# Head mixing of a gated state-space layer: three single projection banks used in turn and one output bank

### What does this kernel compute?

```python
proj = x @ W_in.T
val, gate, Bp, Cp, dt = split(proj)            # Bp, Cp: 32 heads x 128
ld = softplus(dt + dt_bias) * -exp(A_log)
# per head, over the sequence (the chunked scan of the reference gives the same):
CB = einsum("bln,bmn->blm", C, B)              # 256 x 256
M  = CB * exp(cum[l] - cum[m])   where m <= l, else 0
Y  = M @ val + D * val
...
x = x + (Y * silu(gate)) @ W_out.T
x = x + ffn(layernorm(x))                      # eight experts, a later stage
```

### What was edited?

The projection banks become three single banks, and block b of unit t goes to bank (2t + b) mod 3. TensorE waits before each block for the bank to be free; the copies and subtractions go block by block. One output bank is left in place of two, so the evacuation of a finished group must end before the next group's first values matmul; both of its parts move to the step with t % 4 == 2, the first ahead of the low part of block 0, the second between the blocks. One PSUM bank of the eight is unused.

```diff
@@ -505,9 +505,10 @@
         bc = [sc.sb(f"bc{k}", [P, 2, 2, BLK], F32R) for k in range(2)]
         m_h = [sc.sb(f"m_h{k}", [P, 2, LW], F32R) for k in range(2)]
         m_l = [sc.sb(f"m_l{k}", [P, 2, LW], F32R) for k in range(2)]
-        ps_p = [ctx.enter_context(nc.psum_tensor(f"mix_ps_p{k}", [P, 2, BLK], F32)) for k in range(2)]
+        PB = 3
+        ps_p = [sc.bank(f"ps_p{k}") for k in range(PB)]
         ps_c = ctx.enter_context(nc.psum_tensor("mix_ps_c", [P, 2, BLK], F32))
-        ps_y = [sc.bank(f"ps_y{k}") for k in range(2)]
+        ps_y = sc.bank("ps_y")
         small_in, zeroed = sc.sem("small_in"), sc.sem("zeroed")
         w_in = [sc.sem(f"w_in{j}") for j in range(GH)]
         cum_in = [sc.sem(f"cum_in{k}") for k in range(3)]
@@ -621,19 +622,19 @@
 
             def project(t):
                 i, g, q, j = place(t)
-
                 if q == 0:
                     pe.wait_ge(w_lo, g * GH + j + 1)
                 cols = slice(q * BLK, (q + 1) * BLK)
                 for b in range(2):
+                    at_least(pe, bl_done, 2 * t + b - PB + 1)
                     for kt in range(KT):
-                        last = three_passes(pe, ps_p[t % 2][:, b, :], w_h[j][:, kt, b * N:(b + 1) * N],
+                        last = three_passes(pe, ps_p[(2 * t + b) % PB][:], w_h[j][:, kt, b * N:(b + 1) * N],
                                             w_l[j][:, kt, b * N:(b + 1) * N], xh[:, kt, cols], xl[:, kt, cols],
                                             kt == 0, kt == KT - 1)
-                last.then_inc(p_done, 1)
+                    last.then_inc(p_done, 1)
 
             def scores(t):
-                pe.wait_ge(bl_done, t + 1)
+                pe.wait_ge(bl_done, 2 * t + 2)
                 for s in range(2):
                     at_least(pe, ml_done, 2 * (t - 1) + s + 1)
                     for c in range(CPS):
@@ -650,15 +651,15 @@
 
                 if j == 0:
                     pe.wait_ge(vp_done, i + 1)
-                    at_least(pe, y_evac, i - 1)
+                    at_least(pe, y_evac, i)
                 for s in range(2):
                     for c in range(CPS):
                         seen = slice(s * SEQ + c * P, (s + 1) * SEQ)
                         mine = slice(c * SEQ, c * SEQ + SEQ - c * P)
-                        pe.matmul(ps_y[o][:, seen], vp[o][:, s * CPS + c, j, :, :].rearrange("p h q -> p (h q)"),
+                        pe.matmul(ps_y[:, seen], vp[o][:, s * CPS + c, j, :, :].rearrange("p h q -> p (h q)"),
                                   m_h[t % 2][:, s, mine], start=(j == 0 and s == 0 and c == 0), stop=False,
                                   skip_group_check=True)
-                        last = pe.matmul(ps_y[o][0:GCH, seen], vp[o][:, s * CPS + c, j, 0, :], m_l[t % 2][:, s, mine],
+                        last = pe.matmul(ps_y[0:GCH, seen], vp[o][:, s * CPS + c, j, 0, :], m_l[t % 2][:, s, mine],
                                          start=False, stop=(j == GH - 1 and s == 1 and c == CPS - 1),
                                          skip_group_check=True)
                 last.then_inc(pv_done, 1)
@@ -689,11 +690,13 @@
             for t in range(UNITS + 1):
                 if t < UNITS:
                     i, g, q, j = place(t)
-                    act.wait_ge(p_done, t + 1)
                     at_least(act, c_done, 2 * (t - 1))
-                    act.activation(bc[t % 2][:, 0, :, :], ps_p[t % 2][:], ACT.Copy).then_inc(bh_done, 1)
+                    act.wait_ge(p_done, 2 * t + 1)
+                    act.activation(bc[t % 2][:, 0, 0, :], ps_p[2 * t % PB][:], ACT.Copy).then_inc(bh_done, 1)
                     act.wait_ge(msk_done, t + 1)
                     act.activation(dec[t % 3][:], dec[t % 3][:], ACT.Exp).then_inc(exp_done, 1)
+                    act.wait_ge(p_done, 2 * t + 2)
+                    act.activation(bc[t % 2][:, 0, 1, :], ps_p[(2 * t + 1) % PB][:], ACT.Copy).then_inc(bh_done, 1)
                     if q == NBLK - 1 and g + 1 < GROUPS:
                         split_weights(g + 1, j)
                 if t >= 1:
@@ -714,13 +717,13 @@
                 v.wait_ge(pv_done, GH * (i + 1))
                 v.wait_ge(vT_in[k], 16 * (i // 2 + 1))
                 at_least(v, y_out[k], 16 * (i // 2))
-                v.scalar_tensor_tensor(yst[k][:], vT[k][:], d_param[:, g:g + 1], ps_y[k][GCH:, :], ALU.mult, ALU.add
+                v.scalar_tensor_tensor(yst[k][:], vT[k][:], d_param[:, g:g + 1], ps_y[GCH:, :], ALU.mult, ALU.add
                                        ).then_inc(yl_done, 1)
 
             def evacuate_high(i):
                 k = i % 2
                 v.wait_ge(yl_done, i + 1)
-                v.tensor_tensor(yst[k][:], ps_y[k][0:GCH, :], yst[k][:], ALU.add).then_inc(y_evac, 1)
+                v.tensor_tensor(yst[k][:], ps_y[0:GCH, :], yst[k][:], ALU.add).then_inc(y_evac, 1)
 
             v.wait_ge(small_in, 32)
             for j in range(GH):
@@ -732,11 +735,17 @@
                         v.wait_ge(c_done, 2 * (t - 1) + s + 1)
                         v.tensor_tensor(ps_c[:, s, 0:LW], ps_c[:, s, 0:LW], dec[(t - 1) % 3][:, s, :], ALU.mult
                                         ).then_inc(mt_done, 1)
+                if t % GH == 2 and t >= GH + 2:
+
+                    evacuate(t // GH - 1)
                 if t < UNITS:
                     i, g, q, j = place(t)
-                    v.wait_ge(bh_done, t + 1)
-                    v.tensor_tensor(bc[t % 2][:, 1, :, :], ps_p[t % 2][:], f32(bc[t % 2][:, 0, :, :]), ALU.subtract
-                                    ).then_inc(bl_done, 1)
+                    for b in range(2):
+                        v.wait_ge(bh_done, 2 * t + b + 1)
+                        v.tensor_tensor(bc[t % 2][:, 1, b, :], ps_p[(2 * t + b) % PB][:], f32(bc[t % 2][:, 0, b, :]),
+                                        ALU.subtract).then_inc(bl_done, 1)
+                        if b == 0 and t % GH == 2 and t >= GH + 2:
+                            evacuate_high(t // GH - 1)
                     if q == NBLK - 1 and g + 1 < GROUPS:
                         split_weights(g + 1, j)
                 if t >= 1:
@@ -745,10 +754,6 @@
                         v.wait_ge(mh_done, 2 * (t - 1) + s + 1)
                         v.tensor_tensor(m_l[(t - 1) % 2][:, s, :], ps_c[:, s, 0:LW], f32(m_h[(t - 1) % 2][:, s, :]),
                                         ALU.subtract).then_inc(ml_done, 1)
-                if t % GH == 3 and t >= 2 * GH - 1:
-                    evacuate(t // GH - 1)
-                if t % GH == 0 and t >= 2 * GH:
-                    evacuate_high(t // GH - 2)
             evacuate(ITERS - 1)
             evacuate_high(ITERS - 1)
             weights.split_lo(v)
```

### What does the profiler show before the change?

The page is one execution under the profiler, slowest core; times in us unless marked ns, Lnnn a source line. Parts: engine busy times, 40 slices in busy tenths (PEclk is TensorE's granted clock), DMA queues, the critical chain, the costliest instruction groups (busy, mean ns, idle before and its releaser), DMA issues. The chain is left out here.

```text
span 2093.7 us, 33452 instructions
## 1 busy us (share of the span) xinstructions
PE 1940.1 (93%) x11814; PEld 1723.0 (82%) x11814; DVE 1433.7 (68%) x2212; ACT 1044.2 (50%) x1625; POOL 1222.5 (58%) x1730
## 2 busy tenths in 40 slices
PE   3774999999999999999999999998996899999997
PEld 3763989999899899998999999988784688888886
DVE  6895677777767767767768677777457456666663
ACT  3664555555555555555555555555434333333331
POOL 2553666666666666666666666664434455555552
PEclk9886999999999999999999999999997899999998
DMA  3336234333343443433432443440746322112200
GB/s 103 123 128 174 64 81 85 87 82 74 89 81 68 94 81 67 95 81 68 95 81 66 96 82 64 76 83 16 192 140 233 105 61 61 54 55 57 56 21 21
DMA packets 137985, 180.22 MB, mean 86 GB/s; under 512 B 43216, under 2 KB 83312, under 8 KB 137840
## 3 DMA queue, kind: packets, MB, share of 16 engines
q1 hardware_dynamic: 137840, 178.34, 34.3%
HBM read 135.54 MB, written 42.76 MB: 85 GB/s over the span
## 5 line engine op out<-in xcount | busy, mean ns | idle before, releaser
L601 POOL TENSOR_SCALAR mix_dec<-mix_cum,c_cumT 128x256 f32<-128x256 f32 (+1 forms) x1024 | 428.3, 438 | 404.6 <-DVE mix_ps_c L733 396.4
L733 DVE TENSOR_TENSOR mix_ps_c<-mix_ps_c,mix_dec 128x384 f32<-128x384 f32 x512 | 290.0, 567 | 335.3 <-PE mix_ps_c L73 321.5
L694 ACT ACTIVATE mix_bc<-mix_ps_p 128x1024 fp32r<-128x1024 f32 x256 | 263.2, 1028 | 431.4 <-PE mix_ps_p L73 431.4
L71 PE MATMUL mix_ps_p<-m_xh,mix_w_h 128*128 128x512 f32 x1024 | 412.6, 403 | 10.7 <-DVE mix_w_l L710 10.7
L72 PE MATMUL mix_ps_p<-m_xl,mix_w_h 128*128 128x512 f32 x1024 | 400.3, 391 | 0.0
L73 PE MATMUL mix_ps_p<-m_xh,mix_w_l 128*128 128x512 f32 x1024 | 399.8, 390 | 0.0
L607 POOL TENSOR_TENSOR mix_dec<-mix_dec,mix_mask 128x512 f32<-128x512 f32 x256 | 330.7, 1292 | 21.3
L738 DVE TENSOR_TENSOR mix_bc<-mix_ps_p,mix_bc 128x1024 fp32r<-128x1024 f32 x256 | 311.0, 1215 | 3.7 <-ACT mix_bc L694 3.7
L703 ACT ACTIVATE mix_m_h<-mix_ps_c 128x384 fp32r<-128x384 f32 x512 | 250.9, 492 | 117.1 <-DVE mix_ps_c L733 100.5
L71 PE MATMUL mix_ps_c<-mix_bc 128*128 128x256 f32 (+1 forms) x1024 | 283.9, 277 | 3.9 <-DVE mix_m_l L746 3.9
L72 PE MATMUL mix_ps_c<-mix_bc 128*128 128x256 f32 (+1 forms) x1024 | 286.1, 279 | 0.0
(11 more groups left out here) (238 smaller groups left out, 3791.0 us busy)
## 6 DMA issues: line engine op xcount, KB each, us to landing
mix_cum<-cum_scratch SPq DMA_DIRECT2D x64, 1024.0 KB, 9.1
vT_scratch<-e_vs SPq DMA_DIRECT2D x16, 512.0 KB, 3.0
val_scratch<-e_vtok SPq DMA_DIRECT2D x16, 512.0 KB, 2.7
mix_w_raw<-w_bc SPq DMA_DIRECT2D x32, 256.0 KB, 4.0
mix_vst<-val_scratch SPq DMA_DIRECT2D x128, 64.0 KB, 8.3
mix_vT<-vT_scratch SPq DMA_DIRECT2D x64, 128.0 KB, 2.8
y_scratch<-mix_yst SPq DMA_DIRECT2D x64, 128.0 KB, 2.4
out_yb<-y_scratch SPq DMA_DIRECT2D x64, 128.0 KB, 2.9
```

The lines of the kernel that those rows point to most:

```text
L71: pe.matmul(out, wh, xh, start=start, stop=False, skip_group_check=skip)
L601: last = pool.tensor_scalar(dec[t % 3][:, s, c * SEQ:c * SEQ + w], cum[i % 3][:, j, s * SEQ + c * P:(s + 1) * SEQ], ncumT[:, tile, g * GH ...
L694: act.activation(bc[t % 2][:, 0, :, :], ps_p[t % 2][:], ACT.Copy).then_inc(bh_done, 1)
L733: v.tensor_tensor(ps_c[:, s, 0:LW], ps_c[:, s, 0:LW], dec[(t - 1) % 3][:, s, :], ALU.mult).then_inc(mt_done, 1)
```

### What were the times without the change?

| what | value |
| --- | --- |
| time, median of three runs | 2096.7 us |
| profiled execution, its own time | 2095.5 us |
| its span | 2093.7 us |
| TensorE (PE) busy, whole span | 1940.1 us (93%) |
| VectorE (DVE) busy | 1433.7 us (68%) |
| ScalarE (ACT) busy | 1044.2 us (50%) |
| GpSimd (POOL) busy | 1222.5 us (58%) |
| decay multiply on VectorE, L733, mean of one | 567 ns, 512 times |
| copy of the projection's high part on ScalarE, L694 | 1028 ns, 256 times |
| scores' first matmul, first and last start | 199.9 and 1458.1 us |

### Faster or slower?

New time over old: 1.0428, so slower.

The kernel with three projection banks and one output bank took 2188.3 us (median of four runs, 2186.45 to 2189.45), the kernel before beside it 2097.8: a ratio of 1.0428, 95% interval 1.0415 to 1.0441, or 90.5 us more.

What follows compares the result with a forecast made beforehand. The prediction took TensorE to bound the head mixing. Ordinary units would lose 15 to 35 us and evacuation units about 51, together 66 to 86; it forecast 2170 us, a little under the middle, range 2138 to 2190.

Steps and rivals of the forecast that it cites:

- The bound, and nothing to win: Head mixing: TensorE is busy all 200 us of the window, VectorE 149, so the change can only add waits.
- The ordinary unit: Unit without evacuation: the first projection bank comes free too late for TensorE, losing 0.08 to 0.18 us, 192 times.
- the hop between engines and the restart: From VectorE's release of the bank to TensorE's matmul: hop and restart with a weight load, 0.15 to 0.25 us together.
- The half subtraction: VectorE's subtraction for one block instead of both: about 0.69 us, between 0.548 for 384 columns and 1.22 for 1024.
- The evacuation unit, the step that was mis-sized: One unit in four: the evacuation's first part ahead of the subtraction adds about 0.7 us; 64 times 0.8, about 51.
- The evacuation in VectorE's idle time: On VectorE: the evacuation and the extra instructions by themselves would fit in its idle time.
- the second part at no cost: On VectorE: the evacuation's second part and the second block fall after the release, while TensorE works on, costing nothing.
- The strongest way to the other side: VectorE's operations shift earlier, the first bank is free ahead of need, 2097 us stays; chances 0.03 faster, 0.04 the same.

### Why it came out slower, and which steps of the prediction held

The changed kernel took 2188.3 us, 90.5 over the kernel before. The main cause is a loop through two engines that closes with three projection banks in place of four, with the evacuation put inside it. TensorE writes the second block of a projection into the bank of the first block of the unit before, and must wait until VectorE has subtracted from it. VectorE does that only behind the decay multiplies, which need the scores, which TensorE computes behind its last projection block. With the same three banks and one output bank, and that subtraction ahead of the multiplies, the kernel took 2102.1 us, a ratio of 1.0025 in place of 1.0428.

**The bound, and nothing to win.** The prediction took TensorE as the bound of this stage, without idle time to win back. That held: before, TensorE was busy in all of a stretch of 200 us and started 1302 matmuls in it, afterwards 1212, at the same granted clock of 1.00, and the kernel became slower.

**The ordinary unit.** In 63 units, one in four, VectorE also evacuates the output bank; the other 192 or so are ordinary. The prediction found the first bank free at 805.50 where TensorE wanted it at 805.56, and added 0.15 to 0.25 us for the hop between engines and the restart: 0.08 to 0.18 us lost per unit (by these numbers 0.09 to 0.19). The unit took 5.04 us in place of 4.93, so 0.11. The half subtraction, read between two sizes as 0.69, measured 0.68. The share of the restart in the 0.15 to 0.25 stood on no row; measured are 0.05 for the hop and 0.09 for the restart, 0.14 together. With three projection banks, two output banks and the evacuation at its old place the kernel took 2125.9 us, 29.9 over the 2096.05 beside it, and 256 x 0.11 is 28. The restart shows in the timeline of the changed kernel, first its weight load, then the matmuls (start us, duration us, [idle before and its releaser]):

```profile
809.24 0.19 PEld L71 LDWEIGHTS mix_ps_p<-m_xh,mix_w_h 128*128 128x128 f32 x1 [0.24 <-DVE mix_bc L745]
```

The matmul of that load and the one behind it:

```profile
809.26 0.48 PE L71 MATMUL mix_ps_p<-m_xh,mix_w_h 128*128 128x512 f32 x1
809.58 0.39 PE L72 MATMUL mix_ps_p<-m_xl,mix_w_h 128*128 128x512 f32 x1
```

The subtraction ended at 809.19 (it began at 808.51 and took 0.68), the weight load starts 0.05 later, and the matmul behind the released one follows after 0.32 us in place of 0.23. The loss is that 0.09, and up to 0.02 by which the released matmul itself is late. The Trainium skill, "TensorE: Matmul & The Clock Gate", section "Part 2: What happens when you issue a matmul", says that weight loads are pulled ahead of matmuls in flight, so that the next weights load while a matmul runs. By that, a wait in the stream should take this away for the load that waits. The trace agrees: the released load starts 0.02 ahead of its matmul (809.24, 809.26), where in the stream before a load starts 0.22 ahead of its own. That the delay then shows at the matmul behind it is read from the trace alone.

**The evacuation unit, the step that was mis-sized.** The prediction gave it 0.8 us over a unit of before: 0.7 for the first part of the evacuation ahead of the subtraction, and the ordinary loss. A unit of before took 4.93 us, this one 5.95, so 1.02 over. Of the missing 0.22, 0.20 is the evacuation's own term: from the start of the multiplies to the start of the first subtraction it is 1.10 us in an ordinary unit and 2.00 in an evacuation unit, so 0.90. The prediction put the term a little under the instruction's own 0.75. That would fit an instruction that overlaps with its neighbours as the others do, whose successors start 0.07 to 0.10 us before they end. The evacuation starts 0.03 after the multiplies end (822.54 + 1.19 = 823.73, and 823.76), and the subtraction 0.03 after the evacuation: 0.75 + 0.03 + 0.03, and the 0.09 of overlap that is lost. 56 x 0.20 is 11 us of the 18 between the 2170 forecast and the 2188.3 measured. Another 5 are the seven evacuation units that also split weights, which took 1.58 over and not 0.8 (below).

The Trainium skill has a rule for this in "VectorE: DVE Perf Modes", section "Two Vector instructions with no wait between them": as a model, an instruction whose PSUM input starts in another group of 32 partitions than that of the last VectorE instruction that read PSUM is held until all earlier ones have finished. The evacuation's first part reads the output bank from partition 64, its neighbours read PSUM from partition 0. The trace agrees in each case that it shows: the first part is held and so is what follows it (0.03 us after), while the second part, which reads from partition 0 behind a subtraction that does so too, starts at 825.14, 0.09 before that one's end.

**The evacuation in VectorE's idle time, and the second part at no cost.** The prediction said that the evacuation by itself would fit in VectorE's idle time, and that its second part and the second block, behind the release, cost nothing. The first of these failed. The second held in the 56 evacuation units of 5.95 us, where the wait for the projection bank is longer and covers the other, and failed in seven. With four projection banks and one output bank, so without the loop, the kernel still took 2138.7 us, 42.7 over. VectorE has idle time, but the evacuation's 1.4 us stand ahead of the low part of the product, for which the next scores wait, as it frees their bank. An evacuation unit there took 5.47 us against 4.93. It is a second loop, scores, multiply, low part of the product, scores. It is this wait, and not the wait of the values matmul for the single output bank: with both parts of the evacuation in one piece the values matmul came on time, the scores still waited 0.36 us for the low part of the product, and the time was 2137.8. The move of the first part behind the first subtraction, with the three banks, took the unit from 5.95 to 5.47 and the kernel to 2157.4 us.

The seven evacuation units that also split the next weights have still more ahead of the low part of the product. One of them in the changed kernel, VectorE and the scores' first matmul:

```profile
357.01 1.19 DVE L736 TENSOR_TENSOR mix_ps_c<-mix_ps_c,mix_dec 128x384 f32<-128x384 f32 x2 [0.99 <-PE mix_ps_c L73]
...
360.81 1.12 DVE L713 TENSOR_TENSOR mix_w_l<-mix_w_raw,mix_w_h 128x512 fp32r<-128x512 f32 x1
361.85 1.01 DVE L755 TENSOR_TENSOR mix_m_l<-mix_ps_c,mix_m_h 128x384 fp32r<-128x384 f32 x2
362.54 0.36 PE L71 MATMUL mix_ps_c<-mix_bc 128*128 128x256 f32 x1 [0.37 <-DVE mix_m_l L755]
363.53 1.18 DVE L736 TENSOR_TENSOR mix_ps_c<-mix_ps_c,mix_dec 128x384 f32<-128x384 f32 x2 [0.67 <-PE mix_ps_c L73]
```

These seven take 6.51 us, 1.58 over, with three banks and with four, so this second loop sets them. The prediction had no term for them. Their length closes the sums: 192 x 0.11 + 56 x 1.02 + 7 x 1.58 = 89 of the 90.5 us; with four projection banks and one output bank 56 x 0.54 + 7 x 1.58 = 41 of 42.7; with the subtraction ahead of the multiplies, where only these seven are longer (5.67 us), 7 x 0.74 = 5 of 6.0.

So the parts don't add: three banks alone cost 30 us, the one output bank with its early evacuation alone 43, both together 90.5. The 18 over the sum come from the evacuation's place ahead of the subtraction: with its first part behind it the two together cost 61, less than the sum.

**The strongest way to the other side.** The prediction named a shift of VectorE's operations to earlier times with the finer hand-over. That did not happen by itself: in every trace here VectorE runs in the written order, and the subtraction stood behind the multiplies. Written ahead of them it did happen (2102.1 us). The finer hand-over alone changed nothing that could be measured: with four projection banks and two output banks the ratio was 1.0007 (0.9993 to 1.0021).

About 1 us of each of the three sums of unit times stays open. That the forecast came within 18 us is in part luck: the ordinary units were put somewhat too high (15 to 35 us, measured 192 x 0.11 = 21), the evacuation units too low (51, measured 68).

### What carries over to other kernels?

Before a buffer is taken away, follow its new wait around the whole loop: from the wait on the one engine through everything that stands ahead of the release on the other, back to the wait. An engine with a third of its time idle can still be late by its order, and moving one instruction ahead of a wait on which it does not depend (here 2188 to 2102 us) can be worth more than a buffer. Work that is moved into such a unit must be followed to every release behind it, not to the first one alone, and the rare units that carry still other work (here seven of 256) need a sum of their own.

### What did the runs show of the hardware?

- Of instructions on VectorE, those that read PSUM from the same partition on start 0.07 to 0.10 us before their predecessor ends; one that reads from partition 64 between others that read from partition 0 starts 0.03 to 0.04 after, and so does its successor (0.03). Such an instruction cost 0.90 us in a chain, though it took 0.75.
- A projection matmul of 512 columns behind a weight load that had to wait delays the next by 0.09 us (0.32 in place of 0.23), at a granted clock of 1.00.
- Two VectorE instructions of 512 columns took 1.28 us in place of 1.22 for one of 1024, and two ScalarE copies 0.60 each in place of 1.03: 256 more instructions on each engine, and no difference in the kernel's time (ratio 1.0007).
